# Key exponentials turned by 32x32 blocks and a DMA shuffle, q softmax in pairs, out product on plain float32

**Trace summary.** How to read it: one execution, slowest core, us unless ns; L and a number is a source line. 1 busy time by engine, 2 the same in 40 slices (tenths; PEclk the granted TensorE clock), 3 DMA queues, 4 the chain that set the end, 5 groups by cost and what they waited for, 6 DMA issues and landing times. The chain is left out here.

```text
span 1551.8 us, 22766 instructions; the slowest of 8 cores (1541.6 to 1551.8 us)
## 1 busy us (share of the span) xinstructions
PE 1411.1 (91%) x7466; PEld 1068.0 (69%) x7466; DVE 1250.5 (81%) x2349; ACT 1041.1 (67%) x1793; POOL 916.1 (59%) x835
## 2 busy tenths in 40 slices
PE   7599999999999999999999999999998378984798
PEld 6467777777777777777777777777776356662586
DVE  2478899999989998999999999989987468984621
ACT  3577777777777777777777777777775345563510
POOL 0377777777777777777777777777776122232210
PEclk9799999999999999999999999999999579987899
DMA  8311111111111111111111111111100400125111
GB/s 263 99 41 55 55 55 56 68 42 41 42 42 44 53 42 41 42 47 63 42 42 42 42 47 50 41 42 42 37 5 1 156 27 28 35 91 192 63 53 42
DMA packets 30809, 89.64 MB, mean 58 GB/s; under 512 B 3938, under 2 KB 10916, under 8 KB 29412
## 3 DMA queue, kind: packets, MB, share of 16 engines
q1 hardware_dynamic: 30692, 88.19, 17.3%
HBM read 78.74 MB, written 9.44 MB: 57 GB/s over the span
## 5 line engine op out<-in xcount | busy, mean ns | idle before, releaser
L448 POOL TENSOR_TENSOR a_q_sm<-a_q_sm,a_q_inv 128x512 f32<-128x512 f32 x256 | 277.1, 1083 | 266.8 <-DVE a_q_inv L711 266.7
L459 POOL TENSOR_TENSOR a_q_T_lo<-a_q_raw,a_q_T_hi 128x512 fp32r<-128x512 f32 x256 | 342.0, 1336 | 0.2 <-ACT a_q_raw L633 0.2
L525 PE MATMUL a_qT_and_c<-a_k_expT,a_ctxT 128*128 128x512 f32 x512 | 262.1, 594 | 0.0
L612 ACT ACTIVATE a_k_exp<-a_k_bank,a_k_neg 128x1024 f32<-128x1024 f32 x126 | 142.1, 1128 | 97.6 <-DVE a_k_neg L693 97.6
L632 ACT CAST a_q_T_hi<-a_qT_and_c 128x512 fp32r<-128x512 f32 x256 | 151.1, 590 | 74.6 <-PE a_qT_and_c L532 65.2
L698 DVE TENSOR_REDUCE a_q_max<-a_q_bank 128x8 f32<-128x512 f32 x256 | 171.4, 669 | 34.1 <-PE a_q_bank L91 34.0
L701 DVE TENSOR_TENSOR a_q_sm<-a_q_bank,a_q_max 128x512 f32<-128x512 f32 x256 | 177.0, 692 | 8.8
L622 ACT ACTIVATE a_q_sm<-a_q_sm 128x512 f32<-128x512 f32 x256 | 163.9, 640 | 17.4 <-DVE a_q_sm L701 14.0
L691 DVE TENSOR_REDUCE a_k_max<-a_k_bank 128x1 f32<-128x1024 f32 x126 | 151.4, 1202 | 28.0 <-PE a_k_bank L91 28.0
L707 DVE TENSOR_REDUCE a_q_sum<-a_q_sm 128x8 f32<-128x512 f32 x256 | 173.2, 677 | 0.5 <-ACT a_q_sm L622 0.5
L532 PE MATMUL a_qT_and_c<-a_ident,a_q_sm 128*128 128x128 f32 x1024 | 155.8, 275 | 5.1 <-ACT a_q_raw L633 5.1
(11 more groups left out here) (270 smaller groups left out, 3128.3 us busy)
## 6 DMA issues: line engine op xcount, KB each, us to landing
a_ctx<-in_ctx_dram SPq DMA_DIRECT2D x32, 512.0 KB, 4.4
a_x<-in_x_dram SPq DMA_DIRECT2D x32, 512.0 KB, 3.6
a_ctxT<-in_ctx_T_dram SPq DMA_DIRECT2D x32, 512.0 KB, 3.3
b_wq_raw<-in_L_xattn_Wq_dram SPq DMA_DIRECT2D x8, 512.0 KB, 10.7
wo_raw<-in_L_xattn_Wo_dram SPq DMA_DIRECT2D x4, 1024.0 KB, 11.4
sign_raw<-in_L_ffn_sign_dram SPq DMA_DIRECT2D x4, 1024.0 KB, 20.7
kv_ctxT<-in_ctx_T_dram SPq DMA_DIRECT2D x8, 256.0 KB, 5.6
x_scratch<-a_o SPq DMA_DIRECT2D x4, 512.0 KB, 3.8
```

The source lines that it names most:

```text
L448: nc.gpsimd.tensor_tensor(sm, sm, q_inv[s % 2][:, :].unsqueeze(2).to_broadcast([P, H0, D0]), ALU.mult).then_inc(q_normed, 1)
L459: nc.gpsimd.tensor_tensor(lo[:, :, cols], q_raw[m % 2][:, :, :], hi[:, :, cols].bitcast(F32), ALU.subtract).then_inc(q_low, 1)
L525: nc.tensor.matmul(c_bank[:, :], ctxT[i % 2][:, m], k_expT[s % NKX][:, :], start=(m == 0), stop=(m == KT - 1)).then_inc(c_step, 1)
```

**Timings so far.**

- time, median of 3 runs: 1555.49 us (lowest 1552.69)
- profiled execution, span: 1551.8 us, core 6, the slowest of 8 (1541.6 to 1551.8 us)
- busy, share of span: PE 91%, DVE 81%, ACT 67%, POOL 59%
- DVE, q softmax in each step (128x512): max 669 ns, subtract 692, sum 677, reciprocal 203
- DVE, key maximum (128x1024, 4 in a batch): 1202 ns
- DVE, mix (in a batch): 4 x 341 ns, 427, 692
- DVE, add of x (2 in a batch), copy of moments (1): 1086 ns, 2073 ns
- ACT, copy of turned keys, two copies of turned q (in each step): 592, 590, 598 ns
- POOL, multiply with inverse sum, low half of q (in each step): 1083, 1336 ns

**Reference program.**

```python
xn = layernorm(x)
qh = softmax(Wq @ xn, over the 64 rows of each of 8 heads) * 64 ** -0.5   # 512 x 1024
kh = softmax(Wk @ ctx, over the 1024 columns)                             # 512 x 1024
vh = Wv @ ctx
context = einsum('bhdn,bhen->bhde', kh, vh)
out = einsum('bhde,bhdn->bhen', context, qh)
out = Wo @ out + bo
x = x + out / max(norm(out, over rows), 1e-12) * g * sqrt(128)
```

**Change tried.** The keys' exponentials are turned by four 32x32-block transposes of 128x1024 on VectorE, and 16 DMAs (SBUF to SBUF) put the blocks of a batch in place; the 32 TensorE transposes and 8 ScalarE copies of a batch go. The q softmax handles two tiles at once. The out product takes float32 operands, 8 matmuls for 24, without the high and low halves of q and mix. The scaling of the mix moves to ScalarE, the add of x to GpSimd, and `AT` moves pieces.

```diff
-    "ctx_high": -15, "ctx_low": -12, ... "key0": -8, "key1": -6, "key2": -3, "key3": -2, ...
+    "ctx_load": -22, "x_load": -9, "ctxT_load": -7, "shuffle": -7, "x1_store": 19,
+    "ctx_high": -19, "ctx_low": -17, ... "key0": -14, "key1": -12, "key2": -10, "key3": -8, ...
+    "key_turn0": -13, "key_turn1": -11, "key_turn2": -9, "key_turn3": -7, "key_sums": 5,
...
+            def shuffle_k(i):
+                done(sp, k_turned, T0 * i + T0 - 1)
+                done(sp, c_step, KT * (i - 2) + KT - 1)
+                for g in range(QUADS):
+                    for a in range(QUADS):
+                        sp.dma_start(k_expT[i % 2][g * QUAD:(g + 1) * QUAD, :, a * P:(a + 1) * P],
+                                     k_blocks[i % 2][a * QUAD:(a + 1) * QUAD, g::QUADS].rearrange("p m t i -> p m (t i)")
+                                     ).then_inc(k_shuffled[i % 2], 16)
...
-            def turn_k(s):
-                for t in range(T0):
-                    mm = nc.tensor.transpose(kx_bank[:, t * P:(t + 1) * P], k_exp[i % 2][:, t, m * P:(m + 1) * P],
-                                             ident[:, :])
...
-                done(pe, kx_stored, s)
-                nc.tensor.matmul(c_bank[:, :], ctxT[i % 2][:, m], k_expT[s % NKX][:, :], start=(m == 0),
+                    shuffled(pe, i)
+                nc.tensor.matmul(c_bank[:, :], ctxT[i % 2][:, m], k_expT[i % 2][:, m], start=(m == 0),
...
-                    mm = product(nc, o_bank[1 - half][:, :], [m[:, t] for m in mix_hl], [m[:, t] for m in q_T[half]],
-                                 t == 0, t == T0 - 1)
+                    mm = nc.tensor.matmul(out, mix[:, t], q_T[half][:, :, t], start=(t == 0), stop=(t == T0 - 1))
...
-            def copy_kx(s):
-                nc.scalar.copy(k_expT[s % NKX][:, :], kx_bank[:, :]).then_inc(kx_stored, 1)
...
-                nc.scalar.copy(q_T[half][0][:, :, tile * P:(tile + 1) * P], turned)
-                nc.scalar.copy(q_raw[m % 2][:, :, :], turned).then_inc(q_stored, 1)
+                nc.scalar.copy(q_T[half][:, tile].rearrange("p t n -> p (t n)"), qT_bank[:, :]).then_inc(q_stored, 1)
...
+            def turn_k(i, t):
+                nc.vector.transpose(k_blocks[i % 2][:, :, t], k_exp[t % NKE][:, :].rearrange("p (b n) -> p b n", n=QUAD)).then_inc(k_turned, 1)
...
-            def less_max(s):
+            def less_max(n):
+                done(dve, q_ready, 2 * n + 1)
+                nc.vector.tensor_reduce(q_neg[n % 2][:, :], qv, AX.X, ALU.max, negate=True).then_inc(q_maxed, 1)
...
+                                        q_neg[n % 2][:, :].unsqueeze(2).to_broadcast([P, 2 * H0, D0]),
+                                        ALU.add).then_inc(q_less, 1)
...
+            def add_x(i):
+                nc.gpsimd.tensor_tensor(o, x_sb[i % NX][:, :], o, ALU.add).then_inc(x1_made, 1)
```

More of the change, by code:

```diff
@@ L106 @@
 AT = {
[L107 to L110, removed]
-}
+    "ctx_load": -22, "x_load": -9, "ctxT_load": -7, "shuffle": -7, "x1_store": 19,
+    "ctx_high": -19, "ctx_low": -17, "x_stats": -7, "x_scale": -7, "xn": -6, "xn_low": -3, "key0": -14, "key1": -12,
+    "key2": -10, "key3": -8, "key_exp0": -13, "key_exp1": -11, "key_exp2": -9, "key_exp3": -7,
+    "key_turn0": -13, "key_turn1": -11, "key_turn2": -9, "key_turn3": -7, "key_sums": 5,
+    "c_copy": 8, "mix": 9, "scale_mix": 10, "mix_low": 11, "out0": 11, "take0": 11, "out1": 13, "take1": 12, "sums": 14,
+    "norm_floor": 14, "norm_power": 14, "spread": 15, "scale_out": 15, "add_x": 17, "see_x1": 18,
+}
+QUAD = 32
+QUADS = P // QUAD
+BLOCKS = DM // QUAD
 def done(eng, sem, event):
@@ L131, in __init__, with sb @@
     def __init__(self, nc, tiles, sems):
-        def sb(name, shape):
-            return tiles.enter_context(nc.sbuf_tensor(f"a_{name}", shape, F32))
+        def sb(name, shape, dt=F32):
+            return tiles.enter_context(nc.sbuf_tensor(f"a_{name}", shape, dt))
         def sem(name):
             return sems.new(nc.semaphore(f"a_{name}"))
-        self.wqT, self.wkT = sb("wqT_raw", [P, HD0]), sb("wkT_raw", [P, HD0])
+        self.k_blocks = sb("k_blocks0", [P, BLOCKS, T0, QUAD])
+        self.wqT, self.wkT = (self.k_blocks[:, 8 * n:8 * n + HD0 // P].rearrange("p b t i -> p (b t i)") for n in range(2))
         self.bo, self.g = sb("bo", [P, 1]), sb("g", [P, 1])
[L140 to L144, removed]
+        self.x, self.ctxT = sb("x0", [P, DM]), sb("ctxT0", [P, KT, P])
+        self.ctx_raw, self.ctx_low = [], []
+        for r in range(2):
+            with nc.sbuf_tensor(f"a_ctx_raw{r}", [P, DM], F32) as raw:
+                self.ctx_raw.append(raw)
+            self.ctx_low.append(sb(f"ctx_lo{r}", [P, DM], F32R))
+        self.k_expT = sb("k_expT1", [P, KT, HD0])
+        self.wv_rows = self.k_expT[:, 0].rearrange("p (t c) -> p t c", c=P)
+        self.woT = self.k_expT[:, 1].rearrange("p (t o) -> p t o", o=P)
         self.weights_loaded, self.x_loaded, self.ctxT_loaded = sem("weights_loaded"), sem("x_loaded0"), sem("ctxT_loaded0")
@@ L148, in load @@
     def load(self, sp, w):
-        sp.dma_start(self.ctx[0][:, :], w["ctx_4096"][0]).then_inc(self.ctx_loaded[0], 16)
+        sp.dma_start(self.ctx_raw[0][:, :], w["ctx_4096"][0]).then_inc(self.ctx_loaded[0], 16)
         sp.dma_start(self.x[:, :], w["x"][0]).then_inc(self.x_loaded, 16)
-        for tile, source in ((self.wkT[:, :], w["L0_xattn_WkT"]), (self.wqT[:, :], w["L0_xattn_WqT"]),
+        for tile, source in ((self.wkT, w["L0_xattn_WkT"]), (self.wqT, w["L0_xattn_WqT"]),
                              (self.wv_rows, w["L0_xattn_Wv"].rearrange("(t p) c -> p t c", p=P)),
@@ L289, in both, with landing @@
             return sb(f"{name}_hi", shape, F32R), sb(f"{name}_lo", shape, F32R)
+        def landing(name, shape):
+            with nc.sbuf_tensor(f"a_{name}_raw", shape, F32) as raw:
+                pass
+            lo = sb(f"{name}_lo", shape, F32R)
+            return sb(f"{name}_hi", shape, F32R), lo, raw
         def psum(name, width=HALF):
@@ L294, in layer0_attention @@
         k_bank = psum("k_bank", DM)
-        q_bank, kx_bank = psum("q_bank"), psum("kx_bank")
+        q_wide = psum("q_wide", DM)
         qT_and_c = psum("qT_and_c", DM)
@@ L300, in layer0_attention @@
         o_bank = [psum(f"o_bank{r}") for r in range(2)]
-        NX, NKX, NSM = 4, 3, 4
+        NX, NKE, NKS, NPAIR = 4, 2, 3, 3
         ident = sb("ident", [P, P])
@@ L313, in layer0_attention @@
         x_sb = [opening.x] + [sb(f"x{r}", [P, DM]) for r in range(1, NX)]
-        ctx_sb = opening.ctx
         ctxT = [opening.ctxT, sb("ctxT1", [P, KT, P])]
-        ctx_hl = [both(f"ctx_hl{r}", [P, DM]) for r in range(2)]
-        xn = sb("xn", [P, DM])
-        xn_hl = [both(f"xn_hl{r}", [P, DM]) for r in range(2)]
+        ctx_raw = opening.ctx_raw
+        ctx_hl = [(sb(f"ctx_hi{r}", [P, DM], F32R), opening.ctx_low[r]) for r in range(2)]
+        xn_hl = [landing(f"xn_hl{r}", [P, DM]) for r in range(2)]
         ln_stats, ln_mv, ln = sb("ln_stats", [P, 2, 6]), sb("ln_mv", [P, 2]), sb("ln", [P, 4])
[L320 to L328, removed]
+        k_neg, k_inv = sb("k_neg", [P, T0]), sb("k_inv", [P, T0])
+        k_sum = [sb(f"k_sum{r}", [P, T0]) for r in range(NKS)]
+        k_exp = [sb(f"k_exp{r}", [P, DM]) for r in range(NKE)]
+        k_blocks = [opening.k_blocks, sb("k_blocks1", [P, BLOCKS, T0, QUAD])]
+        k_expT = [sb("k_expT0", [P, KT, HD0]), opening.k_expT]
+        q_neg, q_sum, q_inv = ([sb(f"{name}{r}", [P, 2 * H0]) for r in range(2)] for name in ("q_neg", "q_sum", "q_inv"))
+        q_sm = [sb(f"q_sm{r}", [P, 2 * HD0]) for r in range(NPAIR)]
+        q_T = [sb(f"q_T{half}", [P, KT // 2, T0, P]) for half in range(2)]
         c_sb = sb("c_sb", [P, HD0])
         mix = sb("mix", [P, T0, P])
-        mix_hl = both("mix_hl", [P, T0, P])
         sq, n_max, n_inv = sb("sq", [P, DM]), sb("n_max", [P, KT]), sb("n_inv", [P, KT])
         o_sb = [sb(f"o{r}", [P, DM]) for r in range(2)]
-        x1_stats, x1_mv = sb("x1_stats", [P, 2, 6]), sb("x1_mv", [P, 2])
+        x1_stats = sb("x1_stats", [P, 2, 6])
         s_load, s_ident, s_const, s_gain = opening.weights_loaded, sem("ident_made"), sem("consts_made"), sem("gain_scaled")
@@ L345, in layer0_attention @@
         xn_made, xn_low = sem("xn_made"), sem("xn_low")
[L346 to L352, removed]
-            sem(n) for n in ("q_ready", "q_maxed", "q_less", "q_exped", "q_summed", "q_inverted", "q_normed", "q_turned",
[L354 to L359, removed]
+        k_inverted, c_copied, mix_ready, mix_scaled = (
+            sem(n) for n in ("k_inverted", "c_copied", "mix_ready", "mix_scaled"))
+        x1_seen, k_summed = sem("x1_seen"), sem("k_summed")
+        k_ready, k_maxed, k_exped, k_turned = sem("k_ready"), sem("k_maxed"), sem("k_exped"), sem("k_turned")
+        k_shuffled = ring("k_shuffled", 2)
+        q_ready, q_maxed, q_less, q_exped, q_summed, q_inverted, q_normed, q_turned, q_stored = (
```

(157 more changed lines are left out.)

61 lines of the change are left out of this document (25 added, 36 removed).

**Effect.** The edit cost 0.61% of the run time.

The changed kernel took 1564.02 us (median; 1563.56 to 1565.83), the kernel before 1554.87 us beside it. The ratio is 1.0061 with a 95% interval of 1.0046 to 1.0076: slower by 0.6%, where 4% faster was forecast. The profiled execution has spans of 1550.7 to 1561.6 us by core, so all eight are alike.

What follows compares the result with a forecast made beforehand. TensorE was taken to set the pace of 35.5 us a batch; 2.2 us less a batch gave 70 us in 32, and the first batch's wait added 10: 1555 - 70 + 10 = 1495 us, range 1455 to 1550.

Steps and rivals of the forecast that it cites:

- The pace: Layer 0's 32 batches: TensorE sets the 35.5 us pace; net 2.2 us less a batch, 70 us in 32.
- ScalarE and GpSimd only get lighter: Engine loads in layer 0's batches: the change only takes work from these two engines; no size given.
- The out product: TensorE, each batch: float32 matmuls of 512 columns take 0.86 us each, eight cost 1.3 us more a batch.
- VectorE: Each batch: gains 4.8 us of block transposes, falls by some 4 us from about 32.4, staying below TensorE's 33.
- The shuffle: DMA, each batch: 2 MB in 4096 pieces take 6.5 us, with about 28 us before the first context matmul.
- the rival: Shuffle pieces cost 140 ns: 36 us, with loads 41 us a batch, kernel near 1730 us; slower overall had 0.13.
- The opening: First batch: waits once for the shuffle, with transposes some 10 us.

Runs made afterwards that it cites:

- the kernel that this was an edit of: The changed kernel with GpSimd's multiply of q ahead of the power, and the spread and scaling one step later: 1509.37 us, ratio 0.9699.

**Why the prediction was wrong.**

**The pace.** The forecast said that TensorE sets the pace of a batch, so that what its work loses, the batch loses: 2.2 us of 35.5, and 70 us in all. This is the step that failed. TensorE's work did fall: a batch less the waits at its matmuls was 34.7 us before (35.51 - 0.83), 33.1 us after (35.08 - 2.01) and 32.7 us in a later kernel in which the two waits named below were removed (33.57 - 0.87). But the batch fell by 0.43 us only, and the 31 batches together won 13.3 us. Of the 69 us between the forecast of 1495 and the 1564 measured, some 57 lie here.

The main cause: a circle of waits through the norms took over the pace. The sums of squares are made on TensorE, their floor on VectorE, the power that turns them into inverse norms on GpSimd; then TensorE spreads the inverse norms, and VectorE scales the output with them. Behind the power GpSimd has a second piece that TensorE waits for, the multiply of a q pair, which TensorE then turns. With the change the floor came 1.8 us later after the start of the sums (3.71 us for 1.88), behind a pair's work of 2.4 us that VectorE's list holds ahead of it, and TensorE came to the spread 1.0 us sooner. It then waited 1.02 us for the power and 0.79 us at the q turn after it.

In the trace of the changed kernel the circle can be followed once around, from the spread at 606.30 us to the next at 641.39, 35.09 us later. Columns are start, length, engine, line, operation, in brackets the idle time before and what ended it.

```profile
606.99 1.41 DVE L759 SCALAR_TENSOR_TENSOR a_o<-a_o,a_g_scaled,a_o_bank 128x512 f32<-128x512 f32 x2 [1.34 <-PE a_o_bank L596]
...
618.73 0.19 POOL L475 TENSOR_TENSOR a_ln<-a_ln_mv,a_consts 128x1 f32<-128x1 f32 x1 [6.39 <-DVE a_ln_mv L712]
...
619.91 2.35 POOL L502 TENSOR_TENSOR a_o<-a_x,a_o 128x1024 f32<-128x1024 f32 x1
...
622.23 1.89 POOL L491 TENSOR_TENSOR a_q_sm<-a_q_sm,a_q_inv 128x1024 f32<-128x1024 f32 x1
...
624.17 0.65 PE L559 MATMUL a_qT_and_c<-a_ident,a_q_sm 128*128 128x128 f32 x4 [0.19 <-POOL a_q_sm L491]
...
629.60 3.60 PE L581 MATMUL a_o_bank<-a_q_T,a_mix 128*128 128x512 f32 x8
...
633.24 0.69 ACT L676 ACTIVATE a_sq<-a_o_bank,a_bo 128x512 f32<-128x512 f32 x1 [2.10 <-PE a_o_bank L581]
...
634.39 1.12 ACT L638 ACTIVATE a_k_exp<-a_k_bank,a_k_neg 128x1024 f32<-128x1024 f32 x1
...
635.63 1.25 DVE L723 STREAM_TRANSPOSE a_k_blocks<-a_k_exp 128x1024 f32<-128x1024 f32 x1 [3.42 <-ACT a_k_exp L638]
...
641.39 1.09 PE L596 MATMUL a_o_bank<-a_ident,a_n_inv 128*128 128x128 f32 x8 [1.03 <-POOL a_n_inv L497]
```

VectorE waits for the spread, scales the output and works without another recorded wait up to the row statistics of the next x, at 618.65 us. GpSimd waits for these, then takes the row scale, the add of x (which the change had moved to it) and the multiply of a q pair, one behind the other. TensorE's q turn waits 0.19 us for that multiply, and from there TensorE runs without a wait to the end of the out product's second half. ScalarE waits for that, reads it out, and only then makes the exponential of a key quarter; VectorE waits 3.42 us for the exponential, and the next floor stands behind this block turn and a pair's maximum and subtraction. Power and spread follow, and the circle is closed. The wait of 0.19 to 0.22 us is found in 7 of the 11 batches between 400 and 800 us; in the other four TensorE itself came later, at half its clock (last section). So the forecast's "ScalarE and GpSimd only get lighter" was right by busy time and no reason to leave them out: both stand on the circle.

The runs agree that it is a circle and not two waits. With the multiply put ahead of the power the q turn's wait for it went, and the batch stayed at 35.09 us: the circle above doesn't go through that turn. With the spread and the scaling one step later alone the kernel took 1600.7 us, slower than the change as it was: the multiply behind the power then held TensorE for 2.9 us, and the q products behind it held VectorE for 2.75. With both the batch fell to 33.57 us and the kernel to 1509.4 us (ratio 0.970), 14 us over the 1495 that was forecast. With the add of x one step later as well, the batch fell by 0.03 us more; by then TensorE no longer waited for GpSimd. That step alone, in the changed kernel, was not run, so what the add of x costs there is open.

The trace of the kernel before had the warning in it. The power was done 1.85 us before TensorE reached the spread. The forecast's sum was made of busy times alone; it doesn't ask how far apart the two ends of that chain would stand once both had moved.

An engine that takes its list in order makes this possible: in the next batch of the changed kernel the inverse sums of a q pair were ready at 632.2 us, and their multiply began at 641.30, behind the power that had waited for its floor until 639.67. The Trainium skill says on the page "TensorE: Matmul & The Clock Gate", section "Architectural detail: the array is 16× 32×32, not 1× 128×128", that ScalarE's and VectorE's queues are strictly first in, first out and GpSimd's likewise by core; the trace agrees, with those 9.1 us (632.2 to 641.3).

**The out product.** Longer by 1.3 us a batch on float32, was the forecast. Four of its matmuls take 3.43 us to the next start (629.60 to 633.03), 0.86 us each. Right.

**VectorE.** It was to fall by about 4 us a batch. It fell from 32.4 to 28.8 us (365.5/400 x 35.5 and 328.2/400 x 35.1); a block transpose of 128x1024 took 1.23 us where 1.2 had been put. Right, and VectorE's busy time bounded nothing; its order did.

**The shuffle.** It was to be off the path, with the rival that its 512-byte pieces cost 140 ns each. They cost about 41 ns: (0.402 x 1561.6 - 0.173 x 1551.8) us x 16 over 139,264 more packets. SyncE took 10.2 us to issue the 16 DMAs, more than the 6.5 us that had been put for the data. With the shuffle left out a batch stayed at 35.09 us. The rival falls, and the shuffle was off the path of a batch; its own term, 6.5 us, was too small (256 pieces for each DMA engine at 41 ns are 10.6 us a batch). The Trainium skill states on "DMA: Bandwidth & Descriptors", section "Specifications", 512 bytes as the least size for line rate and about 27 GiB/s for an engine; worked out from that page, an estimate of 18 ns a piece. The measured 41 ns are twice that, and the measurement decides.

**The opening.** Put at 10 us, for the first shuffle and its block turns, it cost 22.2 us (first sums at 141.6 us for 119.4): the second term that was mis-sized. The first context matmul came 15 us later and what follows it up to the first sums took 7 more. Rows of the two kernels, 45 to 90 us, kernel before:

```profile
45.00:90.00 45.00, 35.24 (x150) 24.67 (x150) 29.54 (x55) 27.32 (x45) 22.40 (x27) 0.87 0.22 59
```

and after:

```profile
45.00:90.00 45.00, 24.14 (x74) 16.16 (x74) 21.81 (x22) 15.63 (x23) 11.65 (x16) 0.68 0.39 82
```

Every engine does less there, and TensorE's granted clock is 0.68 for 0.87. In the changed kernel seven quarters of keys stand ahead of the first q product in TensorE's list, which comes at 81.1 us; before, four stood ahead and it came at 62.4. The first four pass one after another, 3.6 us each (maxima at 52.96, 56.63, 60.25 and 63.88 us), as each maximum stands in VectorE's list behind the block turn of the quarter before, which waits for its exponential on ScalarE. How much of the 22.2 us this makes stays open. The shuffle alone does not set it: left out, the next context load, which had stood behind it in the queue, reached ScalarE at 77.6 us in place of 81.4, but the first sums came at 138.3 us for 138.7 on the same core. Nor does a later place of the keys help: two steps later, with the loads and the shuffle, the first sums came at 149.6 us, 138.2 in the kernel that this was an edit of, on the same core.

**What to carry to other kernels.**

Where every engine takes a list in order, work saved on the busiest engine moves its side of every exchange with the others. So before such a change is priced, go through the chains that leave that engine and come back to it, and write down the slack of each: when the answer is ready, when it is asked for. A chain with less slack than the change moves is the new bound, and making instructions larger (pairs for singles) lengthens what a short link must stand behind.

When a wait has been found, taking it away alone proves little if it lies on a circle: follow it once around in the trace, move all branches at once, and run each alone beside it. A piece that brings nothing after the circle has been broken may still have stood on it.

**What had not been expected of the hardware.**

TensorE's granted clock fell to half for a few microseconds after the two waits, in six batches of the changed kernel. Rows of one of them (waits of 1.03 us at 464.0 and 0.79 us at 465.9 us):

```profile
450.00:464.00 14.00, 12.97 (x60) 8.44 (x58) 9.75 (x12) 7.33 (x12) 3.87 (x3) 1.00 0.51 120
464.00:468.00 4.00, 3.21 (x16) 2.67 (x17) 3.30 (x5) 1.87 (x4) 4.00 (x2) 0.79 0.38 127
468.00:472.00 4.00, 4.00 (x15) 2.68 (x14) 3.26 (x4) 0.31 (x1) 1.99 (x2) 0.79 0.01 4
```

A mean of 0.79 is 2.4 GHz with a part at 1.2 GHz: a q product there takes 0.43 us to the next start in place of 0.23. Each time it cost 0.9 to 1.0 us, some 6 us in all. With about as much waiting, but further apart (the multiply put ahead of the power), none of it was seen (on core 1 the clock is 1.00 from 300 to 1150 us); with a wait of 2.9 us in one piece 20 of the first 28 batches had it, at 1.3 to 1.6 us each.
